# Agent attention with a resampling layer: the setup of the first image reordered on five queues

## Chip, cores and metric

The kernel runs on all 8 cores of one Trainium2 chip. The batch of 16 images is cut along the batch: each core computes two images with its own copy of the weights, and no core waits for another. The time is device microseconds of the slowest core, the median over executions.

## What is computed

One program computes two layers on x of shape (16, 512, 32, 32). Layer 0, cut to what matters here (`_gn` is a group norm with 32 groups; `pool` averages 32x32 down to 7x7, so 49 agents):

```python
x_flat = x.reshape(B, C, N).transpose(0, 2, 1)          # x here is _gn(x)
q = x_flat @ q_w.T ; k, v = split(x_flat @ kv_w.T)      # 8 heads of 64
a = pool(x, 7).reshape(B, C, 49).transpose(0, 2, 1)
a = a.reshape(B, C, 7, 7)                               # a reshape that mixes channels and agents
a = depthwise_conv3x3(a, dw_w) + dw_b
a = relu(batch_norm(a))
a = conv1x1(a, pw_w) + pw_b
a = a.reshape(B, HEADS, 49, hd)
agg = softmax(a @ k.T * scale) @ v
enh = softmax(q @ a.T * scale) @ agg
x_out = enh @ proj_w.T + proj_b
out = relu(x_out @ enh1_w.T + enh1_b) @ enh2_w.T + enh2_b + x_out
x = x + out
```

Layer 1 adds to x a group norm, an upsampling by two with a 12-tap filter, a bias, a leaky relu with a clamp, and the downsampling back.

## The kernel before

The kernel is written by hand, one instruction stream per engine, with semaphores between them: the blocks `sync` (SP, only DMA issues), `gpsimd` (POOL), `scalar` (ACT), `vector` (DVE) and `tensor` (PE). Each block has a setup for the first image and then `image(b, ahead)` for b = 0 and 1. The second image's pooling, convolution and agents are computed inside the first image's last stage, with code of their own. What the change touches is the setup of the first image alone, and an engine does its steps there strictly in the order in which they are written.

Channels lie on the 128 partitions in four tiles t = 0..3. The steps of the setup, with the lines of the kernel before:

- SP loads x in four tiles (`load_x`, L441). DVE takes statistics of each tile as it comes (`bn_stats`, L1061), then `channel_stats` and `group_norm`, whose many tiny linked steps are filled with `next_sum`: row sums of pooling regions (`pool_rows`, L1110), then seven column sums (`pool_cols`, L1115). There are seven row regions. POOL sums those of `POOL_REGIONS` (L667 and L669, four additions each), DVE the rest. The column sums need all regions. Then the sums are scaled and normalized (L1181, L1185), which posts `pn_ready`.
- PE: `proj_w1(m)` for m = 0..3 makes the product of the projection and the first enhancing weight, 4 products of 128x512 each; "projection product m" below. It needs the loads of `proj` and `w1T`, issued by ACT. `mix` (four 128x128 products with the identity) brings the pooled agents into the other layout; DVE copies them out (`mix_copy`, L1121), SP stores them to DRAM and reads them back reshaped (`mix_bounce`, L449, L451). `spread_taps` is four tiny products for the filter operators. A loop of sixteen 128x1 products makes the bias (`pe_b1`).
- Depthwise convolution: nine taps on 49 values. DVE does tiles 0 to 2 (L1229, L1233, relu L1239), POOL tile 3 with separate multiplications and additions (L679 to L687). `pointwise` (16 products 128x49) is the 1x1 convolution; DVE adds its bias (`pwo_copy`, L1128), SP stores the result and reads it back as agents by heads in two DMAs (`agent_bounce`, L457, L464).
- PE transposes the agents (`turn_agents`, L1589), ACT copies them scaled into `at_bd`, and `fold_agents` multiplies them with w_k (g = 0..3) and w_q (g = 4..7). ACT and DVE split each result in a high and a low part (`g_copy`, `g_rest`, L1142). Then `image(0)` begins with `k_scores` and `q_scores`.
- Loads: ACT issues w_k and w_q after the mixed agents have landed, w_vT, w_projT and w2T after its copy of the agents. SP issues the first half of the turned x (`load_xT`, L487, 1 MB) after `pe_p1` has counted all four projection products, because both use the same memory. ACT rounds w2T in image 0 (`w_2T_hl`, L799), POOL makes the low part (L729) ahead of the normalizing steps of q, for whose result PE's first transposes of q wait (L1740).

PE's order in the setup, whose place decides:

```python
pe.wait_ge(p1_load, 32)
proj_w1(0)
mix(0, 7)
spread_taps()
proj_w1(1)
...
proj_w1(2)
pointwise(0, 5)
...
proj_w1(3)
pe.wait_ge(w_p1_ready, 2)
turn_agents(0)
```

Of the kernel before, what the change touches and what calls it, by code (L numbers as in the profile page):

```python
# [18 lines left out]
CT = C // P  # L19
# [111 lines left out]
TAP_STEPS = 5  # L131

POOL_REGIONS = (0, 2, 6)
# [22 lines left out]
def build(nc, x, x_turned, wq, wk, wvT, pwT, projT, proj, w1T, w2T, dw_w, dw_b, bn_g, bn_b, bn_m, bn_v, pw_b,  # L156
          proj_b, enh1_b, enh2_b, bias, up_f, down_f, out, agent_dram, filt_dram, bias_dram, strip_up_dram, strip_dn_dram):
    with ExitStack() as ctx:
# [204 lines left out]
        rows_ready, conv_last = sem("rows_ready"), sem("conv_last")  # L363
# [66 lines left out]

        def flat(ap):
            return ap.rearrange("p t n -> p (t n)")

        @block.sync
        def _(sp):
# [18 lines left out]
            def agent_bounce(i, first=False):  # L454
# [3 lines left out]
                sp.wait_ge(at_stored, 16 * i + 16)  # L458
# [108 lines left out]
        def _(pool):  # L567
# [94 lines left out]
            for t in range(CT):  # L662
                pool.wait_ge(x_loaded[t], 16)
            for i in POOL_REGIONS:
                r0, r1 = WIN[i]
                plane = xin[:].rearrange("p t (h w) -> p t h w", h=H)
                link(pool.tensor_tensor(rowsum[:, :, i, :], plane[:, :, r0, :], plane[:, :, r0 + 1, :], ALU.add))  # L667
                for r in range(r0 + 2, r1):
                    ins = pool.tensor_tensor(rowsum[:, :, i, :], rowsum[:, :, i, :], plane[:, :, r, :], ALU.add)  # L669
                    if r < r1 - 1:  # L670
                        link(ins)
                ins.then_inc(rows_ready, 1)

            t = CT - 1
            pool.wait_ge(v_tap, 1)
            pool.wait_ge(mix_loaded, 16)
            carry(pool, 0)
            link(pool.tensor_scalar(conv[:, t], mix_in[:, t], tapw[:, t, 4:5], tapb[:, t:t + 1], ALU.mult, ALU.add))  # L679
            for k in (0, 1, 2, 3, 5, 6, 7, 8):  # L680
                (rows, rows_in), (cols_, cols_in) = seen(k // 3 - 1), seen(k % 3 - 1)
                times, sums = (ctmp, pooled)[k % 2][:, t, rows, cols_], conv[:, t, rows, cols_]
                near = mix_in[:, t, rows_in, cols_in]
                tap = tapw[:, t, k:k + 1].rearrange("p (a b) -> p a b", a=1).broadcast_to(list(near.shape))
                link(pool.tensor_tensor(times, near, tap, ALU.mult))
                link(pool.tensor_tensor(sums, sums, times, ALU.add))
# [110 lines left out]
        def _(act):  # L797
# [54 lines left out]
            for t in range(CT):  # L852
                norm_x(0, t)
# [1158 lines left out]
```

## Time and profile before

| | |
|---|---|
| time, median of 3 runs | 550.8 us (550.25 to 551.62) |
| time of the profiled execution | 550.52 us |
| its span on the slowest core (core 1) | 548.5 us |
| PE busy | 501.0 us, 91% |
| DVE, ACT, POOL busy | 61%, 41%, 27% |
| DMA, mean over the span | 48 GB/s |
| granted clock, 44 to 46 us, core 1 | 1.00 |
| issue of w2T on ACT's queue, core 1 | 56.28 us |

PE is busy nearly throughout, and the slices of the page in which it is less busy lie at the start: the first of 40 slices (13.7 us each) has 0 tenths, the second 4, the fourth 6.

### The profile page before, as it was taken

All of it is one profiled execution on the core that took longest, in us unless ns stands there. A gap on an engine that the chain in (4) does not pass through costs nothing.

```text
span 548.5 us, 7779 instructions; the slowest of 8 cores (545.0 to 548.5 us)
## 1 busy us (share of the span) xinstructions
PE 501.0 (91%) x2963; PEld 437.6 (80%) x2963; DVE 333.2 (61%) x735; ACT 227.1 (41%) x389; POOL 148.8 (27%) x243
## 2 busy tenths in 40 slices
PE   0496998897999999999999999888999999999996
PEld 0264998887588888898999999877588888999996
DVE  3782477896632277988564658894631367665564
ACT  0310444284321025575665533473430035765563
POOL 5340083566242001201070044664260001200000
PEclk9978798999999999999999999999999999999999
DMA  8742902000110213001151100000100000010102
GB/s 171 230 134 68 285 27 76 2 1 2 51 27 6 76 39 116 1 2 39 42 167 54 39 1 0 2 0 24 44 15 5 1 0 2 1 39 0 39 1 78
DMA packets 16789, 26.17 MB, mean 48 GB/s; under 512 B 5229, under 2 KB 6013, under 8 KB 16753
## 3 DMA queue, kind: packets, MB, share of 16 engines
q1 hardware_dynamic: 11756, 17.25, 10.4%
q10 hardware_dynamic: 4997, 8.43, 5.3%
q8 instruction: 24, 0.39, 0.3%
q14 instruction: 12, 0.10, 0.1%
HBM read 19.10 MB, written 4.90 MB: 44 GB/s over the span
## 4 chain that ended last, share of the span: by engine, by line
PE 75%; DVE 15%; DMA 5%; ACT 2%; issue 1%; POOL 0%; SPq 0%; ACTq 0%; DVEq 0%
PE psum L1550 67%; PE psum L1836 7%; DMA reg_a<-in_w1T 2%; DMA xin<-in_x 1%; DVE reg_f_r L413 1%; DVE reg_y L1110 1%; DVE reg_a_r L1350 1%; DVE reg_a L1289 1%; DVE reg_y L1273 1%; DVE reg_f_r L1430 1%; DVE reg_m_r L1350 1%; DVE reg_y L1298 1%; ACT reg_a L799 1%; DVE qmax L1297 1%; DVE x_r L1315 1%
## 5 line engine op out<-in xcount | busy, mean ns | idle before, releaser
L1430 DVE TENSOR_TENSOR reg_f_r<-psum,reg_f_r 117x512 fp32r<-117x512 f32 x90 | 61.9, 689 | 61.8 <-ACT reg_f_r L799 61.7
L799 ACT ACTIVATE reg_f_r<-psum 117x512 fp32r<-117x512 f32 x90 | 53.7, 598 | 57.4 <-PE psum L1836 56.8
L1550 PEld LDWEIGHTS psum<-op_dn,reg_y 128*128 128x128 f32 x512 | 67.0, 191 | 6.1 <-DVE reg_y L1464 0.7
L1550 PE MATMUL psum<-reg_a_r,reg_f_r 128*128 128x392 f32 x264 | 65.4, 348 | 4.3 <-DVE reg_a_r L1350 2.8
L1550 PE MATMUL psum<-op_dn,reg_y 128*128 128x117 f32 (+5 forms) x512 | 66.6, 272 | 0.0
L1550 PE MATMUL psum<-reg_f_r,op_up 119*128 119x512 f32 x192 | 60.0, 421 | 0.8 <-DVE reg_f_r L1430 0.8
L988 ACT ACTIVATE reg_y<-psum 128x512 f32<-128x512 f32 x90 | 53.8, 597 | 16.8 <-PE psum L1550 9.6
L1836 PE MATMUL psum<-ident,reg_a 128*117 128x128 f32 x360 | 55.8, 279 | 0.2
L1550 PEld LDWEIGHTS psum<-reg_a_r,reg_f_r 128*128 128x128 f32 x264 | 48.5, 191 | 5.7 <-issue 4.5
L1836 PEld LDWEIGHTS psum<-ident,reg_a 128*117 128x117 f32 x360 | 45.5, 182 | 1.6 <-DVE x L1445 1.0
L972 ACT ACTIVATE reg_a<-x,small 128x416 f32<-128x416 f32 (+2 forms) x24 | 15.1, 671 | 69.0 <-DVE small L1103 69.0
L1550 PE MATMUL psum<-w_2T_hl,reg_y_r 128*128 128x512 f32 x128 | 43.3, 396 | 0.0
L694 POOL TENSOR_TENSOR reg_a<-reg_a 128x512 f32<-128x512 f32 x16 | 24.4, 1538 | 62.6 <-ACT reg_a L799 62.6
L388 POOL TENSOR_TENSOR idle<-ident 128x1 f32<-128x1 f32 x9 | 2.1, 233 | 144.2 <-DVE x L1445 79.9
L1464 DVE TENSOR_SCALAR reg_y<-reg_y 128x512 f32<-128x512 f32 x90 | 39.1, 436 | 2.0 <-ACT reg_y L988 2.0
L1445 DVE TENSOR_TENSOR x<-psum,xin 128x512 f32<-128x512 f32 x16 | 11.0, 689 | 44.3 <-PE psum L1550 44.3
L1550 PE MATMUL psum<-reg_y_r,reg_f_r 128*128 128x392 f32 (+1 forms) x96 | 35.6, 371 | 0.0
L1550 PE MATMUL psum<-reg_m_r,reg_f_r 128*128 128x392 f32 x120 | 31.4, 353 | 4.5 <-DVE reg_m_r L1350 3.5
L1550 PEld LDWEIGHTS psum<-reg_f_r,op_up 119*128 119x128 f32 x192 | 31.5, 190 | 4.3 <-DVE reg_f_r L1430 1.4
L1550 PE MATMUL psum<-reg_y_r,reg_a_r 128*128 128x512 f32 (+2 forms) x80 | 30.3, 383 | 0.0
L768 POOL TENSOR_TENSOR xn_r<-reg_a,reg_y_r 128x512 fp32r<-128x512 f32 x16 | 20.5, 1287 | 32.9 <-DVE reg_a L1409 32.9
L1550 PEld LDWEIGHTS psum<-w_2T_hl,reg_y_r 128*128 128x128 f32 x128 | 24.0, 188 | 5.7
(207 smaller groups left out, 991.9 us busy)
## 6 DMA issues: line engine op xcount, KB each, us to landing
xin<-in_x SPq DMA_DIRECT2D x8, 512.0 KB, 4.8
reg_a<-in_x_turned SPq DMA_DIRECT2D x4, 1024.0 KB, 7.6
out<-x SPq DMA_DIRECT2D x16, 256.0 KB
reg_a<-in_proj ACTq DMA_DIRECT2D x1, 1024.0 KB, 8.5
reg_a<-in_w1T ACTq DMA_DIRECT2D x1, 1024.0 KB, 11.1
reg_y<-in_pwT ACTq DMA_DIRECT2D x1, 1024.0 KB, 11.2
w_k<-in_wk ACTq DMA_DIRECT2D x1, 1024.0 KB, 7.0
w_q<-in_wq ACTq DMA_DIRECT2D x1, 1024.0 KB, 9.7
```

What stands on the lines that cost most here:

```text
L413: return eng.tensor_tensor(xT_ring(n, 1), xT[:, n, :], xT_ring(n, 0).bitcast(F32), ALU.subtract)
L694: pool.tensor_tensor(xT[:, n, :], xT[:, n, :], means, ALU.subtract).then_inc(xT_ready, 1)
L768: pool.tensor_tensor(h1_lo[:, f, cs], h1_tmp[:, i % 2, :], h1_hi[:, f, cs].bitcast(F32), ALU.subtract)\
L799: return act.activation(out_, in_, ACT.Copy, scale=scale)
L972: act.activation(to, of, ACT.Identity, scale=rstd[1][:, t:t + 1], bias=shift[1][:, t:t + 1])\
L988: act.activation(ypt[:, s % RING, :], psum[:, 6 + s % 2, :], ACT.Prelu, alpha=SLOPE).then_inc(leaky_ready, 1)
L1350: dve.tensor_tensor(pT_ring(n, 1), pT[:, n, :], pT_ring(n, 0).bitcast(F32), ALU.subtract)\
L1430: dve.tensor_tensor(win_lo[0:WIN_N, s % 2, :], psum[0:WIN_N, 4 + s % 2, :], win_hi[0:WIN_N, s % 2, :].bitcast(F32), ALU.subtract).then_inc ...
L1445: dve.tensor_tensor(x2[:, t, cs], psum[:, (4 + i) % 8, :], xin[:, t, cs], ALU.add).then_inc(x2_ready, 1)
L1464: dve.tensor_scalar(y, y, CLAMP / ROOT2, -CLAMP / ROOT2, ALU.min, ALU.max).then_inc(y_ready, 1)
L1550: return pe.matmul(out_, lhsT, rhs, start=start, stop=stop, **kw)
L1836: ins = pe.transpose(psum[0:WIN_N, 4 + s % 2, at:at + P], xpad_run[:, 2 * pair + c, start:start + WIN_N], ident[:])
```

## The change

All edits are in the setup of the first image.

- PE: `mix` and `spread_taps` come ahead of projection product 0; the bias products follow product 0, then product 1 and `pointwise`. Products 2 and 3 both come behind `pointwise` and the two transposes after it.
- Row sums: POOL takes four regions instead of three, and both POOL and DVE sum tiles 0 and 1 first, once tile 1 is there, and tiles 2 and 3 later.
- Convolution: ACT makes the nine products of tile 3 (the first with the bias), POOL only adds them. DVE finishes tiles 0 and 1 first, with a semaphore of their own (`conv_first`), then tile 2. `pointwise` takes the tiles in the order 0, 1, 3, 2.
- Agents read back: ACT issues the second of the two DMAs, after its copies of projection products 0 and 1.

```diff
-POOL_REGIONS = (0, 2, 6)
+TAPS_AROUND = (0, 1, 2, 3, 5, 6, 7, 8)
+POOL_REGIONS = (0, 2, 4, 6)
...
+        def tap_product(n):
+            return (ctmp, pooled)[n % 2][:, n // 2]
+        def agent_back(eng, i, hh):
+            eng.wait_ge(at_stored, 16 * i + 16)
+            src = agent_dram[0].rearrange("(t h i d) -> h i t d", t=HEADS // 2, h=2, i=AG)[hh]
+            eng.dma_start(at_in[AG * hh:AG * hh + AG, :, HD * hh:HD * hh + HD], src).then_inc(at_loaded, 16)
...
-                for hh in range(2):
-                    src = agent_dram[0].rearrange("(t h i d) -> h i t d", t=HEADS // 2, h=2, i=AG)[hh]
-                    sp.dma_start(at_in[AG * hh:AG * hh + AG, :, HD * hh:HD * hh + HD], src).then_inc(at_loaded, 16)
+                for hh in range(1 if first else 2):
+                    agent_back(sp, i, hh)
...
             for t in range(CT):
                 pool.wait_ge(x_loaded[t], 16)
+                if t % 2:
+                    for i in POOL_REGIONS:
+                        region_rows(i, slice(t - 1, t + 1))
             t = CT - 1
-            pool.wait_ge(v_tap, 1)
-            pool.wait_ge(mix_loaded, 16)
-            carry(pool, 0)
-            link(pool.tensor_scalar(conv[:, t], mix_in[:, t], tapw[:, t, 4:5], tapb[:, t:t + 1], ALU.mult, ALU.add))
-            for k in (0, 1, 2, 3, 5, 6, 7, 8):
+            for n, k in enumerate(TAPS_AROUND):
...
-                link(pool.tensor_tensor(times, near, tap, ALU.mult))
-                link(pool.tensor_tensor(sums, sums, times, ALU.add))
+                pool.wait_ge(tap_made, n + 2)
+                sums = conv[:, t, rows, cols_]
+                link(pool.tensor_tensor(sums, sums, tap_product(n)[:, rows, cols_], ALU.add))
...
+            act.wait_ge(v_tap, 1)
             act.wait_ge(mix_loaded, 16)
+            act.activation(conv[:, t], mix_in[:, t], ACT.Identity, scale=tapw[:, t, 4:5], bias=tapb[:, t:t + 1]).then_inc(tap_made, 1)
+            for n, k in enumerate(TAPS_AROUND):
+                copy(tap_product(n)[:, rows, cols_], mix_in[:, t, rows_in, cols_in], tapw[:, t, k:k + 1]).then_inc(tap_made, 1)
...
-            for t in range(CT):
-                p1_copy(t)
+            p1_copy(0)
+            p1_copy(1)
+            agent_back(act, 0, 1)
+            p1_copy(2)
+            p1_copy(3)
...
                 for half in range(2):
                     ins = bn_stats(xin, t, half)
+                if t == 1:
+                    for i in mine:
+                        pool_rows(i, slice(0, 2))
...
-                    ins = pool_rows(mine[k])
+                    ins = pool_rows(mine[k], slice(2, CT))
...
-            for k in (4, 0, 1, 2, 3, 5, 6, 7, 8):
-                for t in range(CT - 1):
+            for ts, made in (((0, 1), conv_first), ((2,), conv_ready)):
+                for k in (4, *TAPS_AROUND):
+                    for t in ts:
...
+                order = (0, 1, 3, 2) if i == 0 else range(CT)
...
+            mix(0, 7)
+            spread_taps()
             pe.wait_ge(p1_load, 32)
             proj_w1(0)
-            mix(0, 7)
-            spread_taps()
-            proj_w1(1)
             pe.wait_ge(par_ready, 1)
...
             ins.then_inc(pe_b1, 1)
-            proj_w1(2)
+            proj_w1(1)
             pointwise(0, 5)
...
+            proj_w1(2)
             proj_w1(3)
```

PE in the setup, before: `stat,gmean` is the group statistics, `reg_a` 128x512 a projection product, `ident,reg_m` the mixing, `par,reg_a` the bias products, `reg_m,reg_y` pointwise, `ident,reg_y` the transposes of the agents.

```order
L1550 MATMUL psum<-stat,gmean 128x8
L1550 MATMUL psum<-reg_a 128x512 x4
L1550 MATMUL psum<-ident,reg_m 49x128 x4
L1550 MATMUL psum<-x 117x16
...
L1550 MATMUL psum<-reg_a 128x512 x4
L1550 MATMUL psum<-par,reg_a 128x1 x16
L1550 MATMUL psum<-reg_a 128x512 x4
L1550 MATMUL psum<-reg_m,reg_y 128x49 x16
L1641 MATMUL psum<-ident,x 128x117
L1642 MATMUL psum<-ident,x 128x110
L1550 MATMUL psum<-reg_a 128x512 x4
L1589 MATMUL psum<-ident,reg_y 128x98 x4
```

The same place with the change:

```order
L1573 MATMUL psum<-stat,gmean 128x8
L1573 MATMUL psum<-ident,reg_m 49x128 x4
L1573 MATMUL psum<-x 117x16
...
L1573 MATMUL psum<-reg_a 128x512 x4
L1573 MATMUL psum<-par,reg_a 128x1 x16
L1573 MATMUL psum<-reg_a 128x512 x4
L1573 MATMUL psum<-reg_m,reg_y 128x49 x16
L1667 MATMUL psum<-ident,x 128x117
L1668 MATMUL psum<-ident,x 128x110
L1573 MATMUL psum<-reg_a 128x512 x8
L1616 MATMUL psum<-ident,reg_y 128x98 x4
```

The mixing and the taps have moved ahead of all projection products, two of the four products stand between them and pointwise instead of three with the first ahead, and two stand behind it. The bias products now follow the first projection product directly.

DVE at the start with the change (before, the eight statistics stood in one run, and each row sum was 128x4x32 and stood behind them):

```order
L1080 BN_STATS bns<-xin 128x6 x4
L1129 TENSOR_REDUCE reg_y<-xin 128x2x32 x3
L1080 BN_STATS bns<-xin 128x6 x4
L1085 BN_AGGR stat<-bns 128x2 x4
L1088 TENSOR_TENSOR small<-stat 128x4
L1089 TENSOR_TENSOR stat<-stat,small 128x4
L1129 TENSOR_REDUCE reg_y<-xin 128x2x32
```

Three half row sums have come between the statistics of tile 1 and tile 2. Three more follow among the steps of the norm, where there were four whole ones.

## Rows read from the trace of the kernel before

**Rows 1.** The page's head.

```profile
span 548.5 us, 7779 instructions; the slowest of 8 cores (545.0 to 548.5 us)
```

**Rows 2.** Timeline of PE, core 1 (start us, us, operation, count, idle before and its releaser).

```profile
21.40 5.56 PE L1550 MATMUL psum<-reg_a 128*128 128x512 f32 x8 [5.93 <-DMA reg_a<-in_w1T]
26.89 1.08 PE L1550 MATMUL psum<-ident,reg_m 128*49 128x128 f32 x8
...
28.79 3.70 PE L1550 MATMUL psum<-reg_a 128*128 128x512 f32 x8
32.33 4.01 PE L1550 MATMUL psum<-par,reg_a 128*128 128x1 f32 x32
36.20 6.68 PE L1550 MATMUL psum<-reg_a 128*128 128x512 f32 x8
42.71 3.67 PE L1550 MATMUL psum<-reg_m,reg_y 128*128 128x49 f32 x32
...
46.44 3.61 PE L1550 MATMUL psum<-reg_a 128*128 128x512 f32 x8
54.29 0.89 PE L1589 MATMUL psum<-ident,reg_y 98*128 98x98 f32 x4 [4.24 <-DMA reg_y<-agent_scratch]
55.85 7.07 PE L1550 MATMUL psum<-reg_m,w_k 128*128 128x98 f32 x32 [0.68 <-ACT reg_m L799]
62.76 3.73 PE L1550 MATMUL psum<-reg_m,w_q 128*128 128x98 f32 x32
```

**Rows 3.** Busy time by stretch, core 1 (engines, PEclk, DMA share, GB/s).

```profile
36.00:38.00 2.00, 2.00 (x4) 1.01 (x5) 2.00 (x12) 0.00 (x0) 1.61 (x6) 0.50 0.81 259
...
56.00:58.00 2.00, 2.00 (x10) 2.00 (x11) 1.07 (x2) 1.34 (x3) 0.00 (x0) 0.50 0.78 265
```

**Rows 4.** Timeline of PE, core 4.

```profile
35.49 5.19 PE L1550 MATMUL psum<-reg_a 128*128 128x512 f32 x8
40.51 3.67 PE L1550 MATMUL psum<-reg_m,reg_y 128*128 128x49 f32 x32
...
54.67 5.87 PE L1550 MATMUL psum<-reg_m,w_k 128*128 128x98 f32 x32 [0.68 <-ACT reg_m L799]
```

**Rows 5.** Timeline of DVE, core 1.

```profile
8.44 2.67 DVE L1061 BATCH_NORM_STATS2 bns<-xin 128x6 f32<-128x512 f32 x4 [1.31 <-DMA xin<-in_x]
...
14.74 1.45 DVE L1110 TENSOR_REDUCE reg_y<-xin 128x128 f32<-128x768 f32 x1
...
20.51 0.30 DVE L1115 TENSOR_REDUCE reg_m<-reg_y 128x28 f32<-128x140 f32 x1
...
23.80 0.95 DVE L1185 TENSOR_SCALAR reg_m<-reg_m,small 128x49 f32<-128x49 f32 x4
...
39.31 0.34 DVE L1239 TENSOR_SCALAR reg_m<-reg_m 128x147 f32<-128x147 f32 x1
```

**Rows 6.** Timeline of POOL, core 1.

```profile
12.35 0.45 POOL L667 TENSOR_TENSOR reg_y<-xin 128x128 f32<-128x128 f32 x1 [5.33 <-DMA xin<-in_x]
12.88 1.51 POOL L669 TENSOR_TENSOR reg_y<-reg_y,xin 128x128 f32<-128x128 f32 x3
...
35.88 0.31 POOL L686 TENSOR_TENSOR reg_m<-reg_m 128x42 f32<-128x42 f32 x1
```

**Rows 7.** Timelines of SP (DMA issues) and of ACT, core 1.

```profile
50.10 0.82 SPq L464 DMA_DIRECT2D reg_y<-agent_scratch  x2
...
55.21 0.50 ACT L799 ACTIVATE reg_m<-psum 128x392 f32<-128x392 f32 x1 [4.53 <-PE psum L1589]
```

**Rows 8.** w2T: DMA issues and ACT, PE of core 1; then ACT, PE of core 3.

```profile
reg_a<-in_w2T ACTq DMA_DIRECT2D x1, 1024.0 KB, 14.3
72.11 1.05 ACT L799 ACTIVATE w_2T_hl<-reg_a 128x1024 fp32r<-128x1024 f32 x1
85.84 0.66 PE L1740 MATMUL psum<-ident,reg_y 128*128 128x128 f32 x4 [2.17 <-POOL reg_y L716]
...
72.35 1.06 ACT L799 ACTIVATE w_2T_hl<-reg_a 128x1024 fp32r<-128x1024 f32 x1 [2.16 <-DMA reg_a<-in_w2T]
83.80 0.93 PE L1740 MATMUL psum<-ident,reg_y 128*128 128x128 f32 x4 [2.15 <-POOL reg_y L716]
```

More of the change, by code:

```diff
@@ L672, in _ @@
                 ins.then_inc(rows_ready, 1)
-            t = CT - 1
-            pool.wait_ge(v_tap, 1)
-            pool.wait_ge(mix_loaded, 16)
-            carry(pool, 0)
-            link(pool.tensor_scalar(conv[:, t], mix_in[:, t], tapw[:, t, 4:5], tapb[:, t:t + 1], ALU.mult, ALU.add))
-            for k in (0, 1, 2, 3, 5, 6, 7, 8):
-                (rows, rows_in), (cols_, cols_in) = seen(k // 3 - 1), seen(k % 3 - 1)
-                times, sums = (ctmp, pooled)[k % 2][:, t, rows, cols_], conv[:, t, rows, cols_]
-                near = mix_in[:, t, rows_in, cols_in]
-                tap = tapw[:, t, k:k + 1].rearrange("p (a b) -> p a b", a=1).broadcast_to(list(near.shape))
-                link(pool.tensor_tensor(times, near, tap, ALU.mult))
-                link(pool.tensor_tensor(sums, sums, times, ALU.add))
+            for t in range(CT):
+                pool.wait_ge(x_loaded[t], 16)
+                if t % 2:
+                    for i in POOL_REGIONS:
+                        region_rows(i, slice(t - 1, t + 1))
+            t = CT - 1
+            for n, k in enumerate(TAPS_AROUND):
+                (rows, rows_in), (cols_, cols_in) = seen(k // 3 - 1), seen(k % 3 - 1)
+                pool.wait_ge(tap_made, n + 2)
+                if n == 0:
+                    carry(pool, 0)
+                sums = conv[:, t, rows, cols_]
+                link(pool.tensor_tensor(sums, sums, tap_product(n)[:, rows, cols_], ALU.add))
             pool.tensor_scalar(conv[:, t], conv[:, t], 0.0, None, ALU.max).then_inc(conv_last, 1)
@@ L853, in _ @@
                 norm_x(0, t)
+            t = CT - 1
+            act.wait_ge(v_tap, 1)
             act.wait_ge(mix_loaded, 16)
+            act.activation(conv[:, t], mix_in[:, t], ACT.Identity, scale=tapw[:, t, 4:5], bias=tapb[:, t:t + 1]).then_inc(tap_made, 1)
+            for n, k in enumerate(TAPS_AROUND):
+                (rows, rows_in), (cols_, cols_in) = seen(k // 3 - 1), seen(k % 3 - 1)
+                copy(tap_product(n)[:, rows, cols_], mix_in[:, t, rows_in, cols_in], tapw[:, t, k:k + 1]).then_inc(tap_made, 1)
             load((w_k[:], wk, kq_load), (w_q[:], wq, kq_load))
@@ L1143, in g_rest @@
                     .then_inc(g_low, 1)
+            mine = [i for i in range(POOL) if i not in POOL_REGIONS]
             for t in range(CT):
@@ L1153, in _ @@
             done, rows_added = [0], [0]
-            mine = [i for i in range(POOL) if i not in POOL_REGIONS]
             def next_sum():
```

53 lines of the change are left out of this document (27 added, 26 removed).

## The prediction

> **What bounds the kernel now.** I read the page's head first [rows 1]: spans of 545.0 to 548.5 us, and the time is that of the slowest, so what one unlucky core loses counts. Then the chain that ended last, which is mostly TensorE (PE). Everything that the diff edits belongs to the first image and lies ahead of 66.49 us, the end of the fold products, so the third view is the timeline of PE up to there [rows 2]. The reader is to see a chain of four links. (1) PE starts the first projection product at 21.40 us and the mixing transposes of the pooled agents stand behind it, at 26.89. (2) From there PE has no gap until 50.05: taps, product 1, the bias products (128x1), product 2, then pointwise at 42.71. (3) Pointwise ends at 46.38, VectorE (DVE) adds the bias, the agents go to DRAM and back, product 3 fills 3.61 us of that, and PE sits idle for 4.24 until 54.29. (4) The fold with w_k takes 7.07 us and the same number of products with w_q 3.73.
>
> The fourth view is the granted clock [rows 3]. PE is at 0.50, the 1.2 GHz level, in 36 to 38 us, after the 128x1 products, and again in 56 to 58, after the idle bounce; between them, in 44 to 46, it has 1.00, 2.4 GHz (the profile's table). That is why product 2 takes 6.68 us where product 3 takes 3.61. Core 4 shows the same two dips with less in them: 5.19 and 5.87 us [rows 4]. Last, DVE and POOL [rows 5, 6], which decide when the pooled agents are ready, and the loads [rows 7].
>
> The tap sums are no bound: DVE is done with them at 39.65 [rows 5], 3.06 us before pointwise starts. So what the change does to the convolution (products of one tile on ScalarE, tiles 0 and 1 finished first) is worth nothing by itself. Its cover is PE's products ahead of pointwise. Nine small operations on ScalarE (ACT) are bounded by 0.50 us each, its 128x392 copy [rows 7], 4.5 us in all; in the other direction almost nothing. They delay the issue of w_k and w_q by at most that, and both have some 20 us until the fold.
>
> **The change, part by part**, on core 1's profiled execution (550.52 us, its span 548.5 and 2.0 around it).
>
> a) *Pooled agents ready.* POOL gets four regions instead of three, in two halves, 128x64 instead of 128x128 elements, four linked operations each. A 128x128 operation takes 0.45 and starts 0.53 after the one before; a 128x42 one takes 0.31 [rows 6]. Between them 128x64 is 0.35, so a region is 3 x 0.43 + 0.31 = 1.60 and eight half regions 12.8 us. They begin when tile 1 is there, at 8.46 [rows 5], and end at 21.3. DVE has one row reduction less: three of half size (0.75 each, half of 1.45) before tile 2's statistics delay those by 1.1 us, three behind them replace four whole ones (5.6 us), so DVE comes to the column sums 2.0 us earlier, at 18.5 instead of 20.51, and waits for POOL. The columns start 0.8 later than before. The scaling then ends at 24.75 + 0.8 = 25.5. Bounds: if half the elements were half the time (0.22), DVE decides, 2.0 earlier; if they cost as much as whole ones (0.45), eight times 2.0 us end at 24.5, 4.0 later. I take +0.8, being nearest to the 128x42 row.
> [...]
>
> b) *Order on PE.* Mixing starts at 25.5, not at 26.89: 1.4 earlier. But it and the taps (together 1.90 us, from 26.89 to 28.79) now are the first work after ten idle microseconds (PE was last busy 5.93 ahead of 21.40, at 15.47) [rows 2], and product 0 comes behind them. PE is slow on starting, as product 0 shows (5.49 against 3.54 for product 3). The fold's two halves give the ratio of small products, 7.07 to 3.73, so 1.90 becomes 3.5 (bounds 1.9 and 3.8). Product 0 starts at 29.0.
>
> c) *Product 0*: 5.49 as before, bounds 3.54 and 7.07 (twice that): to 34.5. *Bias products*: 3.87, to 38.4. *Product 1*, which now follows them as product 2 did: core 4's 5.02 from start to start, to 43.4; bounds 3.54 with no low clock, 7.07 with nothing else. Pointwise starts at 43.4 instead of 42.71: **+0.7**. One product of 3.54 to 6.51 has been taken off the front, yet its time is spent again on starting 4.1 us later and on the slow mixing and taps.
>
> d) *Bounce.* Products 2 and 3 run in it, 7.1 us, and the answer was 7.9 us after pointwise, so they fit. The second read back is issued by ACT next to SP's, which takes off one issue of 0.41 us [rows 7]: **-0.4** (bounds 0 and -0.8). ACT waits there for the store, and queued behind it are the copies of products 2 and 3, which are not ready before.
>
> e) *Fold.* PE's gap shrinks from 4.24 us to about 0.4. With the clock kept, w_k costs 3.73: -3.3 on core 1, -2.1 on core 4 [rows 2, 4]. I take **-2.7**.
>
> f) *w2T.* The load of the turned x waits for the last projection product, which now ends some 3.5 us later after pointwise; its megabyte shares the DMA engines with w_vT, w_projT and w2T, issued right after the agents' copy. w2T was issued at 56.28 (the profile's table), landed 14.3 us later, near 70.6, and was read at 72.11, some 1.5 in hand [rows 8]. The fold asks 2.7 sooner, and I estimate the landing 1.0 later against the agents (between nothing and the whole 2.7). ACT would then stand 2.2 us. On core 3 it already waits 2.16 for it, and yet PE's next wait for POOL is 2.15 there and 2.17 on core 1, so that much is free once, by slack which POOL's split of w2T mostly uses up. On cores as late as 3 it is not free again: **+0.8** (0 to 2.7).
>
> g) *Slowest of eight.* c) and e) hang on when the clock turns, which differs between cores; the time is the worst of them. Half of the 1.5 us between product 2 on core 1 and on core 4: **+0.7**.
>
> Sum: 0.7 - 0.4 - 2.7 + 0.8 + 0.7 = -0.9, thus **549.6 us**, 0.2% under the median of 550.8 (the profiled execution is 0.3 under it). What this kernel's measurement can tell from no change is 0.3%, 1.65 us.
>
> **The rivals.**
> *B, the front wins.* Product 1 finds the clock high (c: 3.54, -1.5), g falls away (-0.7), POOL's half operations cost 0.3 (-0.5): 546.9. For it: the bias products, 3.9 us long, have a dense product right before them and one right behind, and the clock may turn only after product 1 is under way, or not at all. Against: after them every core's product 2 was slow.
> *C, the clock turns against it, slower.* Place: the bias products. They now follow product 0 directly, which PE enters cold. If its clock comes up only in the last third of that product, it falls again inside the bias products and stays down through product 1. Price: product 0 5.9 (+0.4), bias products half slow (+0.9), product 1 7.07 (+2.1), on the slowest core in place of g (-0.7): +2.7 and, with the agents so late that nothing is left over, f in full (+0.8): 553.1. It decides from where product 0 still runs slow when half of it is done. Core 1's low stretch already covers a whole product; core 4's does not.
> *D, the fold stays slow.* The gap before the fold is then not closed: some 0.4 idle, 0.89 for the transposes and 0.68 for ACT's copy [rows 2]. Without e, and so without f: 551.5. A page of the Trainium skill speaks for this one (TensorE: Matmul & The Clock Gate, Part 4): transposes do not count as activity for the clock as products do. Rows 2 can't tell, since the idle time stands right before them.
> *E, the row sums are late.* Small operations on POOL cost what large ones do (upper bound of a, 3.2 more): 552.8, decided where a 128x64 operation takes over 0.42 us.
>
> **How the numbers follow.** Forecast 0.37, B 0.36, C 0.14, D 0.06, E 0.07. The forecast and D lie within 0.3% of 550.8 (549.15 to 552.45), B below, C and E above: faster 0.36, same 0.43, slower 0.21. The range goes from B with a little more (both bounds of f and d on its side), 546.2, to C, 553.1.
>
> **What would show it.** In the profile after: first column sum on core 1 near 21.3, waiting for POOL; mixing near 25.5, ahead of product 0; low clock in product 1 (about 5 us) and pointwise at 43 to 44; two products back to back behind it, the agents' transposes less than 1 us later, and w_k and w_q folds of equal length, 3.7 us; first scores near 64. ACT's first copy of w2T should wait for its load on most cores. I am wrong if pointwise starts before 42 on the slow cores (B), if product 1 takes over 6 us there (C), or if the w_k fold stays above 5 (D).

## The result, and the profile after

The changed kernel takes 550.27 us (median of 20 runs) where the kernel before took 551.55 beside it: ratio 0.9972, 95% interval 0.9960 to 0.9985. That is 1.3 us, within the 0.3% that the forecast called no change. In some executions of these kernels the cores of a die, or a pair of them, run at a lower granted clock and take longer; the ratios and the core means in this document leave such executions out (but for two of e2's), and the medians do not. Over the executions that count, the mean of the eight cores went from 545.9 to 544.5 us, and the slowest of the eight from 549.3 to 547.9. The gap between the two hardly moved, 3.5 us before and 3.4 after.

The profiled execution took 550.89 us, 0.4 more than that of the kernel before, so the two traces show where the gain goes and not the 1.3 us. First its spans and clocks by core:

```profile
core 1: 544.1 us, clock 0.998
...
core 4: 548.6 us, clock 0.981
...
core 6: 547.8 us, clock 0.989
core 7: 541.2 us, clock 0.999
```

Two cores stand out, and they have the lowest clocks. PE's timeline on core 4, the slowest (start us, us, operation, count, idle before and its releaser; it answers to [rows 2], and its last line is a score product):

```profile
23.40 1.95 PE L1573 MATMUL psum<-ident,reg_m 128*49 128x128 f32 x8 [9.33 <-DVE reg_m L1207]
25.27 1.71 PE L1573 MATMUL psum<-x 9*117 9x16 f32 x8
26.92 6.57 PE L1573 MATMUL psum<-reg_a 128*128 128x512 f32 x8
33.33 4.24 PE L1573 MATMUL psum<-par,reg_a 128*128 128x1 f32 x32
37.43 6.43 PE L1573 MATMUL psum<-reg_a 128*128 128x512 f32 x8
43.70 3.67 PE L1573 MATMUL psum<-reg_m,reg_y 128*128 128x49 f32 x32
...
47.42 7.04 PE L1573 MATMUL psum<-reg_a 128*128 128x512 f32 x16
54.30 0.50 PE L1616 MATMUL psum<-ident,reg_y 98*128 98x98 f32 x4
55.63 3.80 PE L1573 MATMUL psum<-reg_m,w_k 128*128 128x98 f32 x32 [0.83 <-ACT reg_m L809]
59.27 3.72 PE L1573 MATMUL psum<-reg_m,w_q 128*128 128x98 f32 x32
...
78.23 0.67 PE L1573 MATMUL psum<-reg_m_r,reg_f_r 128*128 128x392 f32 x1 [3.61 <-DVE reg_f_r L1154]
```

The same on core 7:

```profile
23.43 1.94 PE L1573 MATMUL psum<-ident,reg_m 128*49 128x128 f32 x8 [9.12 <-DVE reg_m L1207]
...
26.95 5.77 PE L1573 MATMUL psum<-reg_a 128*128 128x512 f32 x8
32.55 3.63 PE L1573 MATMUL psum<-par,reg_a 128*128 128x1 f32 x32
36.04 3.68 PE L1573 MATMUL psum<-reg_a 128*128 128x512 f32 x8
39.56 3.67 PE L1573 MATMUL psum<-reg_m,reg_y 128*128 128x49 f32 x32
```

Both cores start the mixing within 0.03 us of each other and differ by 4.1 at pointwise, all of it in product 0, the bias products and product 1. Six of eight cores are like core 7: product 1 takes 3.68 there. Core 6 is like core 4 (bias products 4.61, product 1 6.05). The busy time by stretch of core 4 shows that it is the clock (columns: engines, granted clock, DMA share, GB/s):

```profile
34.00:36.00 2.00, 2.00 (x20) 2.00 (x19) 1.86 (x10) 0.13 (x1) 0.34 (x1) 1.00 1.01 354
36.00:38.00 2.00, 2.00 (x10) 1.91 (x10) 1.61 (x8) 0.00 (x0) 0.00 (x0) 0.54 0.94 366
38.00:40.00 2.00, 2.00 (x3) 0.67 (x2) 0.00 (x0) 0.00 (x0) 0.00 (x0) 0.50 0.07 28
```

The clock goes to 0.50, the 1.2 GHz level, just behind 36, before the bias products are over. PE is busy all the time in these three stretches.

**Against core 1 before** [rows 2], which was the slowest then, the path of core 4 reads: mixing 3.5 earlier, pointwise 1.0 later (43.70 against 42.71), transposes of the agents level (54.30 against 54.29), w_q fold 3.5 earlier (59.27 against 62.76), then 2.8 given back by the time of the first transposes of q (85.18 against 85.84) and 0.8 spread over the rest. The fold's gain was there in full. What took most of it away on this core is w2T: PE's fourth score product waits 3.61 us where it waited 1.03 on core 1 before, since ACT waits for the load, here on core 4:

```profile
55.88 1.58 ACTq L852 DMA_DIRECT2D reg_a<-in_w2T  x1
...
74.05 1.06 ACT L809 ACTIVATE w_2T_hl<-reg_a 128x1024 fp32r<-128x1024 f32 x1 [5.33 <-DMA reg_a<-in_w2T]
```

It landed 18.1 us behind its issue, not 14.3 as on core 1 before [rows 8]; by core it was 13.4 to 17.2 before and is 14.2 to 18.1 now. Inside PE's wait, near 77, the clock fell too, and it stayed at 0.50 until about 83.9: 2.6 of the 2.8 us are the longer wait, and the rest is this.

The loss differs by core. From the w_q fold to the transposes of q it took 23.1 us on all eight cores before. Now it takes 23.1 on cores 0, 5 and 6 and 23.8 to 25.9 on the other five, 24.2 in the mean. Core 6 reaches pointwise 1.5 us behind core 4, loses nothing here and ends 0.8 us ahead of it. What made core 4 the slowest is the two losses together.

DVE and POOL on core 1, for the row sums (they answer to [rows 5, 6]; the second fence is POOL):

```profile
15.65 0.80 DVE L1129 TENSOR_REDUCE reg_y<-xin 128x64 f32<-128x384 f32 x1
...
21.00 0.30 DVE L1134 TENSOR_REDUCE reg_m<-reg_y 128x28 f32<-128x140 f32 x1 [2.62 <-POOL reg_y L678]
```

```profile
9.13 0.32 POOL L676 TENSOR_TENSOR reg_y<-xin 128x64 f32<-128x64 f32 x1 [2.10 <-DMA xin<-in_x]
9.53 1.11 POOL L678 TENSOR_TENSOR reg_y<-reg_y,xin 128x64 f32<-128x64 f32 x3
10.60 0.32 POOL L676 TENSOR_TENSOR reg_y<-xin 128x64 f32<-128x64 f32 x1
```

One half region takes 1.47 from start to start, eight 11.7. DVE waits 2.62 for them, at the first column sum.

### The profile page after: what moved, and what is told of

Its sections match the earlier page's. It is cut to its first block, busy times and chain, and to the rows that moved or that the text cites. A ratio compares the mean times of both kernels' runs of the same rounds, so it can differ in the third digit from the quotient of the medians.

```text
span 548.6 us, 7809 instructions; the slowest of 8 cores (540.7 to 548.6 us)
## 1 busy us (share of the span) xinstructions
PE 502.3 (92%) x2963; PEld 438.8 (80%) x2963; DVE 331.4 (60%) x738; ACT 229.2 (42%) x398; POOL 150.5 (27%) x254
## 4 chain that ended last, share of the span: by engine, by line
PE 70%; DVE 15%; DMA 5%; POOL 5%; ACT 2%; issue 2%; SPq 0%; ACTq 0%; DVEq 0%; POOLq 0%
PE psum L1573 63%; PE psum L1863 6%; DMA reg_a<-in_w2T 3%; DVE reg_f_r L415 1%; DVE reg_y L1129 1%; POOL reg_y L678 1%; DVE reg_a_r L1373 1%; DVE reg_a L1312 1%; DVE reg_f_r L1453 1%; DVE reg_m_r L1373 1%; DMA reg_m<-agent_scratch 1%; ACT reg_a L809 1%; POOL reg_m L662 1%; POOL reg_m L661 1%; DVE reg_y L1296 1%
## 5 line engine op out<-in xcount | busy, mean ns | idle before, releaser
L1487 DVE TENSOR_SCALAR reg_y<-reg_y 128x512 f32<-128x512 f32 x90 | 39.1, 437 | 2.0 <-ACT reg_y L1007 2.0
L1573 PEld LDWEIGHTS psum<-reg_m_r,reg_f_r 128*128 128x128 f32 x120 | 22.4, 192 | 8.0 <-issue 8.0
```

Source lines behind the costliest of these rows:

```text
L1487: dve.tensor_scalar(y, y, CLAMP / ROOT2, -CLAMP / ROOT2, ALU.min, ALU.max).then_inc(y_ready, 1)
L1573: return pe.matmul(out_, lhsT, rhs, start=start, stop=stop, **kw)
```

## The experiments

Each kernel was timed beside the kernel before. The ratio is the number to compare, not the median. "Mean core" is the mean span of the eight cores. Pointwise is its earliest and latest start among the eight cores of the profiled execution.

| kernel | median us | ratio (95%) | mean core | pointwise |
|---|---|---|---|---|
| before | 550.6 to 551.6 | 1 | 545.9 | 40.5 to 43.0 |
| changed | 550.27 | 0.9972 (0.9960 to 0.9985) | 544.5 | 39.6 to 45.2 |
| e1 interleave | 546.52 | 0.9910 (0.9891 to 0.9929) | 542.5 | 39.4 to 40.8 |
| e2 w2T first | 550.16 | 0.9982 (0.9956 to 1.0007) | 544.3 | 39.1 to 45.4 |
| e3 three regions | 547.56 | 0.9924 (0.9906 to 0.9941) | 542.7 | 37.8 to 44.2 |
| e4 mixing behind | 544.94 | 0.9873 (0.9849 to 0.9896) | 540.4 | 37.4 to 39.6 |
| e5 bounce only | 548.88 | 0.9957 (0.9940 to 0.9974) | 543.0 | 37.3 to 41.7 |
| e6 three edits | 548.29 | 0.9948 (0.9933 to 0.9963) | 543.7 | 36.5 to 39.8 |
| e7 taps on POOL | 548.97 | 0.9957 (0.9941 to 0.9973) | 544.3 | 40.0 to 45.1 |
| e8 warm | 549.04 | 0.9938 (0.9913 to 0.9962) | 541.1 | 36.8 to 44.4 |
| e9 behind, w2T first | 548.53 | 0.9865 (0.9845 to 0.9885) | 539.6 | 36.9 to 39.7 |
| e10 behind, w2T first, warm | 541.74 | 0.9838 (0.9823 to 0.9853) | 538.1 | 35.3 to 37.5 |
| e11 behind, filled | 546.39 | 0.9921 (0.9906 to 0.9936) | 540.1 | 36.5 to 42.6 |
| e12 quarter bias | 542.76 | 0.9837 (0.9815 to 0.9859) | 538.5 | 36.6 to 38.5 |

The theory at the start: product 1 and the bias products are slow on those cores whose clock falls in the bias products, and the slowest of these sets the time. Rivals: the place of the mixing, the row sums, or w2T is what holds it back.

**e1: the bias products spread between the four quarters of product 1.**

```diff
                 for k in range(CT):
                     ins = mm(psum[:, 6, m:m + 1], p1_in[:, k, P * m:P * m + P], par[:, 7, k:k + 1], k == 0, k == CT - 1)
-            ins.then_inc(pe_b1, 1)
-            proj_w1(1)
+                if m == CT - 1:
+                    ins.then_inc(pe_b1, 1)
+                proj_w1(1, (m,))
```

> The sixteen 128x1 bias products are issued in four groups of four, each ahead of one quarter of projection product 1, instead of in one run ahead of it. Theory: the change gives each core some 4 us, and takes them back on the one or two of the eight whose clock falls inside the run of bias products (product 1 then takes 6.0 to 6.4 us instead of 3.7, the bias products 4.2 to 4.6 instead of 3.6); the time is that of the worst. Then no core's clock may fall ahead of pointwise, projection product 1 and the bias products together take 7.1 to 7.3 us on all eight, the slowest span falls from 548 to about 545, and the time is 3 us under the change's, about 547 (ratio to the kernel before 0.992 to 0.994). Rival: the slow cores are slow for another reason (late loads, the wait for w2T); then the spans of the slowest stay at 547 to 549 and the ratio at 0.997.

3.4 us faster than the changed kernel by the ratios. PE on core 4:

```profile
33.00 0.95 PE L1573 MATMUL psum<-par,reg_a 128*128 128x1 f32 x8
33.81 1.10 PE L1573 MATMUL psum<-reg_a 128*128 128x512 f32 x2
34.75 0.95 PE L1573 MATMUL psum<-par,reg_a 128*128 128x1 f32 x8
```

Groups and quarters run at full clock on all eight cores, and pointwise starts within 1.4 us of each other. The mean core gains 2.0 and the slowest 3.5.

**e2: ACT loads w2T first**, ahead of w_vT and w_projT.

```diff
-            load((w_vT[:], wvT, v_load), (w_projT[:], projT, proj_load))
+            load((w2_in, w2T, w2_load), (w_vT[:], wvT, v_load))
...
-            load((w2_in, w2T, w2_load))
+            load((w_projT[:], projT, proj_load))
```

> ACT issues the load of w2T ahead of w_vT and w_projT instead of behind them. Theory (the late landing of w2T hands back part of the fold's gain): ACT's wait for w2T, 5.33 us on core 4 with the change, goes to nothing, PE's wait for the rest of x's split at its fourth score product goes from 1.0 to 3.6 us by core back to 1.0 on all, and the time falls by 1 to 2 us on the late cores (ratio 0.993 to 0.996). Rival: POOL's chain sets PE's next wait anyway, so that what PE no longer waits at the fourth product it waits at the first transposes of q (2.15 becomes 3 or more); the time stays as with the change (0.997).

The wait for the load is gone on all cores, the fourth score product waits 1.02 or 1.03 again, and the stretch from the w_q fold to the transposes of q takes 23.1 on all eight, 1.1 less than with the change in the mean. The ratio all the same does not differ from the changed kernel's. Without the two of its executions that took over 554 us the mean core is 543.8, 0.7 lower than with the change, and the slowest 547.2. On three cores the clock fell in the bias products and on two more in product 1, and core 6, which sets the time, is one of the three (pointwise at 45.4). So w2T took back part of the gain but did not decide the time. The rival, that POOL's wait of 2.15 would grow to 3 or more, is refuted: it stays at 2.15.

**e3: POOL sums three regions again** (in two halves as in the change, DVE four).

```diff
-POOL_REGIONS = (0, 2, 4, 6)
+POOL_REGIONS = (0, 2, 6)
```

> POOL sums three regions again instead of four, still in two halves; DVE sums four. With the change POOL takes 1.47 us per half region, 11.7 in all, and DVE waits 2.7 us for it on core 4. With three, POOL ends 2.9 us sooner, DVE has two more half sums of 0.75 to 0.8 and is the bound: pooled agents 1.2 us earlier than with the change. If PE's chain from the mixing on sets the end, all cores gain 1.2 us (ratio 0.995); if something else does (tap sums, loads), nothing.

Mixing starts at 21.7 to 23.8 instead of 23.4 to 25.5, on average 1.8 earlier, which is what the mean core gained; by the ratios it is 2.6 faster, twice what was expected. And this although the clock fell in the bias products on five cores of eight. With the mixing at the head of PE's stream, POOL's fourth region is on the path: what the mixing starts earlier, the mean core ends earlier.

**e4: mixing and taps back behind product 0**, all else as changed.

```diff
-            mix(0, 7)
-            spread_taps()
             pe.wait_ge(p1_load, 32)
             proj_w1(0)
+            mix(0, 7)
+            spread_taps()
```

> The change with mixing and taps back behind projection product 0; the bias products, product 1 and pointwise follow them, products 2 and 3 stay in the bounce. This takes the move of the mixing alone away. Product 0 then runs in PE's idle time from 21 us, mixing starts near 26.5, bias products 28.5, product 1 32, pointwise not before its tap sums are done: agents mixed at 27.6 plus 4.6 for the bounce, or DVE's 12.2 us from copy to last tile, so near 37 to 38 instead of 39.6 to 45. Theory (PE's work ahead of pointwise is the bound and starting later was a loss): pointwise 2 to 5 us earlier than with the change, ratio 0.991 to 0.994. Rival (the mixing first is what pays, by way of earlier tap sums): slower than the change, 0.999 or more.

5.5 us faster than the changed kernel by the ratios. PE on core 7, its slowest:

```profile
21.94 5.34 PE L1573 MATMUL psum<-reg_a 128*128 128x512 f32 x8 [6.57 <-DMA reg_a<-in_w1T]
27.21 1.07 PE L1573 MATMUL psum<-ident,reg_m 128*49 128x128 f32 x8
28.22 0.97 PE L1573 MATMUL psum<-x 9*117 9x16 f32 x8
29.16 4.34 PE L1573 MATMUL psum<-par,reg_a 128*128 128x1 f32 x32
33.36 6.44 PE L1573 MATMUL psum<-reg_a 128*128 128x512 f32 x8
39.64 3.67 PE L1573 MATMUL psum<-reg_m,reg_y 128*128 128x49 f32 x32
```

Product 1 is slow on all eight cores here (5.2 to 6.7), and pointwise still starts 3.0 earlier on average and 5.5 on the last core. Product 0 fills the time in which PE would wait for the pooled agents, and mixing and taps take 2.0 instead of 3.5. Moving the mixing ahead was the part of the change that cost. The clock falls in the bias products or product 1 on every core here, in e9 and in e10 too, so these kernels are faster in spite of it.

**e5: the kernel before with product 2 behind pointwise**, nothing else of the change.

```diff
             mix(0, 7)
             spread_taps()
-            proj_w1(1)
...
-            proj_w1(2)
+            proj_w1(1)
             pointwise(0, 5)
...
+            proj_w1(2)
             proj_w1(3)
```

> The kernel before with one part of the change alone: projection product 2 stands behind pointwise, next to product 3. Mixing stays behind product 0, row sums, tap products and read back as before. Theory (the two products in the bounce are the whole gain of the change, and the mixing's place takes it back): PE reaches pointwise one product earlier, near 39.5 on a core with the slow product, and waits there about 0.3 us for the convolution, which ended at 39.65 before; w_k fold 3.8 on all cores; 545.5 us, at most 1 over the kernel with the mixing put back (544.94 in its run). Rival (row sums and tap products carry part of that kernel's gain): 547 or more, with a wait of over 1 us ahead of pointwise.

The rival was right: 548.88. On five cores PE waits 1.8 to 2.8 us for DVE's tiles ahead of pointwise; there pointwise takes 4.2 to 7.0 and products 2 and 3 behind it 8.0 to 9.6. On the other three it takes 3.74 and 7.04. The row sums are not on the path in e4, as the pooled agents are ready before product 0 ends (the scaling at 23.8 and the mixing at 24.96 on its core 2). The read back is not on it either, as in both kernels PE comes to the agents' transposes without a wait. What is left for e4's lead of 4.6 us over e5 is the convolution's new division, which removes the wait ahead of pointwise; e4 with the old convolution was not run, so this is argued and not shown.

**e7: the convolution undone in the changed kernel**, POOL doing products and sums of tile 3 and DVE three tiles together, as before the change.

```diff
-            for ts, made in (((0, 1), conv_first), ((2,), conv_ready)):
+            for ts, made in (((0, 1, 2), conv_ready),):
...
+                link(pool.tensor_tensor(times, near, tap, ALU.mult))
+                link(pool.tensor_tensor(sums, sums, times, ALU.add))
```

> The changed kernel with its convolution undone: POOL makes products and sums of tile 3, DVE does tiles 0 to 2 together. Theory (pointwise waits for nothing but PE's own order): the last tile is ready near 38 to 39, on the cores whose clock falls still 3 us ahead of pointwise, on the others within 1 us of it; 550.3, within 0.3% of the changed kernel. Rival (the convolution matters): over 552.

No loss: 0.9957, its interval overlapping that of the changed kernel; pointwise 3.67 on all cores with no wait. This holds with what the prediction said of the convolution, that it is worth nothing by itself in the changed order. With e5 it suggests that the tap products on ACT pay only once PE is early.

**e6: e4, e1 and e2 together.**

> The changed kernel with three edits: mixing and taps back behind product 0, the bias products split in four groups between the products of product 1, and w2T loaded first on ACT's queue. Theory: bias products and product 1 take 7.3 to 8 us instead of 10.8, so PE is at pointwise before the convolution is done and waits for it 1 us or more; pointwise then ends with tile 2, about 1.6 earlier than with the mixing put back alone; the ACT wait for w2T is gone: 542.5 to 543.5. Rival (the convolution was already the bound with the mixing put back, or the fourth score product's wait is given back at the transposes of q): 544.5 to 545.

Both the theory and its rival missed: 548.29, by the ratios 4.1 above e4. PE on core 1:

```profile
33.78 1.10 PE L1573 MATMUL psum<-reg_a 128*128 128x512 f32 x2
36.47 5.71 PE L1573 MATMUL psum<-reg_m,reg_y 128*128 128x49 f32 x32 [1.59 <-DVE reg_m L1262]
...
42.38 8.23 PE L1573 MATMUL psum<-reg_a 128*128 128x512 f32 x16
```

Its busy time by stretch:

```profile
34.00:36.00 2.00, 0.88 (x2) 0.05 (x1) 2.00 (x12) 1.34 (x4) 1.59 (x6) 1.00 0.90 290
36.00:38.00 2.00, 1.53 (x14) 1.56 (x14) 1.79 (x8) 0.00 (x0) 0.12 (x1) 0.98 1.05 388
38.00:40.00 2.00, 2.00 (x11) 2.00 (x11) 1.06 (x6) 0.00 (x0) 0.00 (x0) 0.50 0.83 318
```

The interleaving did what it should here (7.3 us for both), so PE came to pointwise before the convolution and stood 1.59 us. The clock then fell at about 38, inside pointwise, and stayed low into the products behind it: 2.0 us lost in pointwise, 1.2 behind it. Four other cores did the same. The w2T edit is not the cause (e9). On three cores (2, 5 and 6) the clock had already fallen in the interleaved products, near 31; there pointwise took 6.90 with no wait ahead of it. These three have the longest spans of the execution, 544.7 to 545.2 us against 541.5 to 543.4 on the five with the wait, so the time is set by the fall in the interleaved products, and the wait costs the other five.

**e9: e4 and e2**, without the interleaving.

> The changed kernel with the mixing and taps back behind product 0, and w2T loaded first on ACT's queue; no interleaving. Theory (what spoiled the combination of three edits was the 1.6 us wait ahead of pointwise that the interleaving opened, in which the clock fell through pointwise and the products behind it): product 1 5.2 to 6.7 again, no wait at pointwise, pointwise 3.7 and products 2 and 3 7.04, w_k fold 3.8 on all cores; the fourth score product waits 1.03 instead of 1.3 to 3.4, of which the transposes of q give back part: 543.5 to 544.9. Rival (the earlier load of w2T spoiled it): 547 or more, pointwise or the products behind it slow.

0.9865, as e4 within its interval: no wait at pointwise beyond 0.5 us, no more than 0.2 lost in it and nothing behind it on any core. The earlier load of w2T spoils nothing. The mean core is 0.8 lower than in e4, but the kernel before was 0.3 lower beside it too.

**e11: e6 with half of product 2 moved into the wait.**

```diff
+            proj_w1(2, (0, 1))
             pointwise(0, 5)
...
-            proj_w1(2)
+            proj_w1(2, (2, 3))
             proj_w1(3)
```

> The combination of three edits (mixing back, bias products interleaved, w2T first) with half of product 2, two products of 128x512 (1.85 us), moved ahead of pointwise, into the wait that it had there. Theory (the wait was what the clock fell in): no wait ahead of pointwise, pointwise 3.7 on the cores that had 5.1 to 5.7, at 11.0 us behind the mixing's start; the rest of product 2 and product 3 5.2; the agents are then waited for under 1 us. Cores whose clock falls already within the interleaved products stay slow: 543 to 545.5. Rival (the clock falls on work of its own, not on the wait): pointwise 5 or more as before, 548.

Pointwise is 3.67 to 3.89 on all cores and the products behind it 5.33, so the fall in pointwise does not come without the wait (whether the missing wait or the added dense work keeps the clock is not told apart). But on four cores the clock fell in the interleaved products, and now the bounce is left open again: PE waits up to 2.6 us for the agents, and w_k takes 5.4 to 6.1 on four cores. At 0.9921 it is 3 us above e9.

**e8: five products of 128x512 in PE's idle time ahead of the mixing** (the identity by a tile of x, into a bank that product 0 overwrites).

```diff
+            for _ in range(5):
+                mm(psum[:, 0, :], ident[:], xin[:, 0, 0:HALF], True, True)
             mix(0, 7)
```

> The changed kernel with five products of 128x512 more on PE ahead of the mixing, in its idle time; their results are overwritten, the output is unchanged. They are ready long before the pooled agents and end before them. Theory (PE enters product 0 cold and so leaves it late in its high clock, which decides whether the bias products fall): if the clock does not last over the idle time up to 23.4, nothing changes, 550.3 and mixing 1.94; if it lasts, mixing 1.08, product 0 near 3.7 to 4.5 instead of 5.8 to 6.5, pointwise 2 to 3 us earlier, and the fall in the bias products stays or comes on all cores: 547 to 549. Rival (the fall hangs on something else than what stood before): the fall in the bias products on two or three cores as before at the high clock too.

Mixing takes 1.07 on all cores, so the clock is still high when the 1.2 to 2.8 us of idle time that are left end. What follows goes with how long that idle time was. PE on core 7 and on core 6:

```profile
23.36 1.08 PE L1573 MATMUL psum<-ident,reg_m 128*49 128x128 f32 x8 [2.02 <-DVE reg_m L1207]
...
25.26 3.70 PE L1573 MATMUL psum<-reg_a 128*128 128x512 f32 x8
```

```profile
25.23 1.08 PE L1573 MATMUL psum<-ident,reg_m 128*49 128x128 f32 x8 [2.76 <-DVE reg_m L1207]
...
27.40 6.77 PE L1573 MATMUL psum<-reg_a 128*128 128x512 f32 x8
```

On the three cores that waited 1.2 to 2.0 us product 0 took 3.70. On the five that waited 2.4 to 2.8 the clock fell 1.4 to 2.3 us after PE had resumed, in the taps or in product 0, and this took 5.1 to 5.4 on three of them and 6.4 and 6.8 on cores 1 and 6. These two lose the clock in the bias products once more, and core 6 sets the time. The mean core gains 3.4 over the changed kernel, the ratio 1.9.

**e10: e9 with four such products ahead of product 0.**

```diff
+            for _ in range(4):
+                mm(psum[:, 0, :], ident[:], xin[:, 0, 0:HALF], True, True)
             pe.wait_ge(p1_load, 32)
             proj_w1(0)
```

> As the kernel with the mixing put back and w2T first, and four products of 128x512 more on PE in its idle time ahead of product 0; their results are overwritten, the output is unchanged. Theory (product 0 runs cold because PE idles before it): product 0 3.7 to 4.5 instead of 5.6, mixing at the pooled agents' end, 23.5 to 25, which is 2 earlier; the convolution is then the bound, at 10.65 behind the mixing's start, and a wait ahead of pointwise of up to 1.5 comes up on cores where the bias products keep the clock; 542.5 to 544. Rival (a wait there costs the clock, as in the combination): pointwise over 5 and products 2 and 3 over 8 on those cores, 545 to 548.

The fastest kernel with the full output, 541.74. PE on core 5, its slowest:

```profile
15.77 5.40 PE L1573 MATMUL psum<-xin,ident 128*128 128x512 f32 x8
21.17 3.70 PE L1573 MATMUL psum<-reg_a 128*128 128x512 f32 x8
25.04 1.07 PE L1573 MATMUL psum<-ident,reg_m 128*49 128x128 f32 x8 [0.17 <-DVE reg_m L1207]
...
26.99 4.75 PE L1573 MATMUL psum<-par,reg_a 128*128 128x1 f32 x32
31.61 6.01 PE L1573 MATMUL psum<-reg_a 128*128 128x512 f32 x8
```

Product 0 is 3.6 to 3.7 on all eight cores. On six of them it follows the added ones with no idle time, on two after 1.05 and 2.31 us. By the Trainium skill (TensorE: Matmul & The Clock Gate, Part 1) the throttled state is the default and activity releases it; this trace agrees, product 0 taking 3.70 on core 5 here, behind added products, and 5.34 on core 7 in e4, behind 6.57 us of idle time. Against e9 the mean core gains 1.5 us, though the intervals of the two ratios overlap.

**e12: only the first quarter of each bias sum**, in the changed kernel, 4 products of one column in place of 16. It leaves out three quarters of the bias, so its output differs.

```diff
-                for k in range(CT):
-                    ins = mm(psum[:, 6, m:m + 1], p1_in[:, k, P * m:P * m + P], par[:, 7, k:k + 1], k == 0, k == CT - 1)
+                ins = mm(psum[:, 6, m:m + 1], p1_in[:, 0, P * m:P * m + P], par[:, 7, 0:1], True, True)
```

> The changed kernel with 4 of the 16 bias products (128x1): only the first quarter of each of the four sums of the enhancing bias is computed, so that part of the output differs. Theory (the clock falls in the bias products, 3.6 us in which PE moves one column per instruction): bias products 0.9, product 1 3.7 on all cores and none with a low clock ahead of pointwise; pointwise near 36.8 to 38.5, that is 2.7 earlier on a core that kept its clock in the changed kernel and 6 earlier on one that lost it; spans of all cores within 3 us of each other; 544 to 545.5. Rival (the clock falls because product 0 was entered cold, whatever stands behind it): product 1 5 to 6.5 on two or more cores, 547 to 548.

542.76, better than expected. PE on core 6:

```profile
27.60 6.77 PE L1573 MATMUL psum<-reg_a 128*128 128x512 f32 x8
34.21 0.95 PE L1573 MATMUL psum<-par,reg_a 128*128 128x1 f32 x8
35.02 3.68 PE L1573 MATMUL psum<-reg_a 128*128 128x512 f32 x8
```

Product 1 is 3.68 on all eight cores, also behind a product 0 of 6.77. Of the 7.4 us against the changed kernel 2.7 are bias products that are not made; the rest is the clock on the slowest cores. The rival, that a product 0 entered at the low clock is enough for the fall, is refuted: in the changed kernel the fall ahead of pointwise needs the long run of one-column products.

## Why the prediction came out as it did, step by step

**Steps a and b, the pooled agents and the mixing.** On core 1 the first column sum was forecast near 21.3, waiting for POOL, and the mixing near 25.5; they came at 21.00 with a wait of 2.62, and at 25.49. The half operation took 0.32, not 0.35 (rival B had 0.3), and eight half regions 11.7, not 12.8; POOL began 0.7 later than assumed, so the two misses nearly cancel, and the start of the mixing was hit in part by luck. Mixing and taps took 3.5 as forecast. Rival E is refuted. That the fourth region itself costs 1.8 us on the mean core, 2.6 by the ratio, where the mixing stands first (e3) was not seen: the sum took the mixing's start as it came and did not ask what three regions would give.

**Step c, product 1, failed in its form.** I gave it 5.02, between 3.54 and 7.07. No core took that. Over the changed kernel, e2, e3 and e7, which share this order (mixing at the low clock, product 0, sixteen bias products), the 32 cores of the profiled executions show three values: 3.68 on 14, 5.38 on 4, 5.9 to 6.6 on 14. Their mean is 5.04, so the size was right for a mean and wrong for every core. Where product 0 took 5.1 to 5.2, product 1 took 5.38; where it took 5.3 to 5.9, 3.68; where it took 6.0 or more, the bias products slowed too and product 1 took 5.9 or more. Without exception. This is what rival C described (it decides from where product 0 still runs slow), and rival B described the other cores. By the prediction's own sign, product 1 over 6 us, C is what happened on the two slowest cores. Both came true in one execution, C on cores 4 and 6, B on the six others, and since the slowest core is the time, B's cores count for nothing. C's price was smaller than written: it put pointwise at 46.8 (43.4 and its 3.4), and these cores have 43.70 and 45.18, core 4 because its mixing began 2.1 us before core 1's.

**Step d, the bounce, was sized too low.** The products fit: seven cores turn the agents 6.9 us behind the end of pointwise, when the products end, where core 1 before took 7.9. That is -1.0 and not -0.4, beyond the bound of -0.8. On core 6 PE waits 0.93 for the agents and takes 8.0. In e11, where PE waits for it, the agents come 5.9 to 8.0 behind pointwise, and before 7.9 to 9.7; how much of that the second queue brings was not run by itself.

**Step e, the fold, held.** w_k takes 3.80 on all eight cores and w_q the same or less (3.72 where the trace has all its products), where before w_k took 7.07 on core 1. Rival D, for which the Trainium skill spoke (TensorE: Matmul & The Clock Gate, Part 4), is refuted for this place: 0.50 us of transposes and 0.83 of waiting did not let the clock fall. From the start of the transposes to the w_q fold core 4 took 4.97 us and core 1 before 8.47: -3.5, more than the -2.7 that I took between two cores.

**Step f, w2T, was sized too low for the slowest core.** +0.8 was forecast, with waits on most cores. ACT waits 2.1 to 5.3 on all of them, and on core 4 the stretch from the w_q fold to the transposes of q takes 25.9 instead of 23.1, +2.8, just over the upper bound. Over the eight cores it is +1.1, near the forecast. My estimate let the load land 1.0 later against the agents; on core 4 it took 18.1 us from its issue instead of 14.3.

**Step g** took half of one difference between two cores, 0.7. The gap between the mean core and the slowest was 3.5 before and 3.4 after, and the interleaving (e1) brings it to 1.9. Between core 7 and core 4 the clock is worth 4.1 us at pointwise, more than any term of this sum.

**The number was right in part by luck.** Along core 4 against core 1 before, the terms came out as +1.0 up to pointwise (forecast +0.7), -1.0 for d (-0.4), -3.5 for e (-2.7), +2.8 for f (+0.8) and +0.8 over the rest (g, +0.7): +0.1, forecast -0.9. A bounce and a fold worth 1.4 more than forecast stand against a w2T that cost 2.0 more. So 549.6 beside 550.3 comes from a sound mechanism in e, a c whose value no core took, and misses of d, e and f that nearly cancel. And the prediction missed the larger point: with the rest of the change in place, the mixing's move alone costs 5.5 us (e4), since product 0 had been filling the wait for the pooled agents.

What stays open: why the clock falls within interleaved products on three to four cores in e6 and e11, and on none in e1. In e6 and e11 the falls came with a short product 0 (5.1 to 5.6) and not with a long one, the other way round than in the changed kernel's order, and in e1 two cores with a short one (5.20 and 5.41) kept the clock; no run tells apart what sets it. Nor does one show why the long run of one-column products costs the clock on all eight cores where the mixing stands behind product 0 (before, e4, e5, e9, e10) and on two to six of eight where it stands ahead.

## What to carry to other kernels

Before moving a short step to the head of an in-order queue, ask what the step that it overtakes was covering: here product 0 covered the wait for the mixing's input. Where the slowest of eight cores is the time, price a clock fall by its worst branch and not its mean. Breaking up the sparse stretch is worth a trial and no sure remedy: it kept the clock on all cores in e1 and lost it on three and four in e6 and e11. And after each gain look at which engine PE now waits for: a wait of 1.6 us ahead of pointwise, opened by a shorter stretch before it, cost another 3.2 in low clock on core 1 of e6.

## What the runs showed of the hardware

- The clock can fall in one-column products while PE is busy throughout: granted 1.00, then 0.50 from just behind 36 to 43 us on core 4 of the changed kernel. A quarter of them, 0.95 us, between dense products kept it on all cores (e12).
- In e6 the wait of 1.59 us ended at 36.47 on core 1, PE then worked at the full clock and lost it at about 38, in the middle of work. In e8 it was the same behind waits of 2.4 to 2.8 us (five cores, the fall 1.4 to 2.3 us after PE resumed), while waits of 1.2 to 2.0 us behind five dense products were followed by no fall ahead of the bias products, and one of 2.31 us ahead of product 0 in e10 by none either. So where a product is slow, look also at the waits that ended before it began.
- POOL's additions of 128x64 cost 0.32, against 0.45 for 128x128 and 0.31 for 128x42 [rows 6]: halving the elements saved 29%, and a third less again saved nothing to speak of.
